# A fused decoder kernel: score steps cut in two, sampling index moved to VectorE, a new order of steps

## The edit

Each score step becomes two steps, `_s` and `_t`, so that the scheduler may put other TensorE work between the passes. When several single banks are open, the scheduler takes the one that has been free longest rather than the one freed last, and prefers one whose neighbour is not open. The sampling index runs on VectorE in nine instructions that round by adding and subtracting 1.5 * 2^23, with a new ScalarE instruction for the second distance. The wide keys and values of a1 are multiplied from 128 rows rather than 64. COST, ARRIVES, WINDOW, LEAD and all of DEFER are new, and with them the order on every engine.

```diff
+STRETCH = S / (S - 1)
+ROUND = 1.5 * 2 ** 23
...
               (f"{l}_s", PE, [f"{l}_kbd"], *([] if l == "a0" else [f"S {l}_s"])),
-              (f"{l}_shift", DVE, [f"{l}_s"]),
+              (f"{l}_t", PE, [f"{l}_s"]),
+              (f"{l}_shift", DVE, [f"{l}_t"]),
...
-    ("g0_index", POOL, ["g0_pos"]),
+    ("g0_index", DVE, ["g0_pos"]),
...
             if takes[0][0] == "M":
-                slots.sort(key=lambda n: n ^ 1 not in open_at)
-            for (kind, use), n in zip(takes, slots[-len(takes):]):
+                slots.sort(key=lambda n: n ^ 1 in open_at)
+            for (kind, use), n in zip(takes, slots[:len(takes)]):
...
-WINDOW = 0
-LEAD = 2075
+WINDOW = 97
+LEAD = 3250
+SECOND_PASS = ("a0_t", "a1_t", "a2_t")
...
-                        mm = pe.matmul(ps[:, (2 + c) * P:(3 + c) * P], W["a1_wk"][:, c * P:(c + 1) * P], latT[t],
+                        mm = pe.matmul(ps[:, (2 + c) * P:(3 + c) * P], whole["a1_wk"][:, c * P:(c + 1) * P], lat_rows[t],
...
-                def strips(l, t, strip):
-
-
-                    for phase in range(2):
-                        for bank in range(2):
-                            mm = strip(phase, bank)
-                        if phase == 0:
-                            first_strips[0] += 1
-                            mm.then_inc(strips_done, 1)
-                            pe.wait_ge(strips_done, first_strips[0])
-                    mm.then_inc(filled(f"{l}_s", t)[0], 1)
+                def strips(l, t, phase, strip):
+
+
+                    if phase == 1:
+                        pe.wait_ge(strips_done, first_passes[l, t])
+                    for bank in range(2):
+                        mm = strip(bank)
+                    if phase == 0:
+                        first_passes[l, t] = len(first_passes) + 1
+                        mm.then_inc(strips_done, 1)
+                    else:
+                        mm.then_inc(filled(f"{l}_s", t)[0], 1)
...
                 def distances(t):
                     act.wait_ge(*done("g0_index", t))
-                    act.activation(dist[t], dist[t], ACT.Abs).then_inc(did["g0_abs"], 1)
+                    d = pw[t][:, 1, :]
+                    act.activation(dist[t][:, 0, :], d, ACT.Abs)
+                    act.activation(dist[t][:, 1, :], d, ACT.Abs, scale=-1.0, bias=1.0).then_inc(did["g0_abs"], 1)
...
+                def sampling_index(t):
+
+                    w = [pw[t][:, i, :] for i in range(3)]
+                    L, Linv, Lpos = (lens[:, i, t:t + 1] for i in range(3))
+                    dve.wait_ge(*done("w_cnc", 0))
+                    dve.wait_ge(*done("g0_pos", t))
+                    link(dve.tensor_scalar(w[0], pos[t], Linv, ROUND, ALU.mult, ALU.add))
+                    link(dve.tensor_scalar(w[0], w[0], ROUND, L, ALU.subtract, ALU.mult))
+                    link(dve.tensor_tensor(w[1], pos[t], w[0], ALU.subtract))
+                    link(dve.tensor_scalar(w[2], w[1], 0.0, Lpos, ALU.is_lt, ALU.mult))
+                    link(dve.scalar_tensor_tensor(out=w[2], in0=w[1], scalar=STRETCH, in1=w[2], op0=ALU.mult, op1=ALU.add))
+                    link(dve.tensor_scalar(w[0], w[2], ROUND - 33.0, ROUND, ALU.add, ALU.subtract))
+                    by_half = lambda a: a.rearrange("p (a n) -> p a n", a=2)
+                    i0 = idx[t][:, :, 0:40]
+                    link(dve.tensor_scalar(i0, by_half(w[0]), -S / 2, S / 2 - 2.0, ALU.max, ALU.min))
+                    dve.tensor_tensor(idx[t][:, :, 40:80], i0, i0, ALU.mult)
+                    dve.scalar_tensor_tensor(out=by_half(w[1]), in0=by_half(w[2]), scalar=-32.5, in1=i0, op0=ALU.add,
+                                             op1=ALU.subtract).then_inc(did["g0_index"], 1)
```

More of the change, by code:

```diff
@@ L304 @@
     "g0_low": 440,
-    "a0_s": 1150,
-    "a2_s": 1150,
-    "a1_s": 1200,
     "a1_kbd": 620,
@@ L311 @@
     "f0_rnorm": 1500,
+    "g0_index": 2250,
+    "g0_abs": 430,
+    "a0_s": 600,
+    "a0_t": 600,
+    "a2_s": 600,
+    "a2_t": 600,
+    "a1_s": 500,
+    "a1_t": 500,
 }
-ARRIVES = {"p_xT": 6600, "w_bias": 80000, "p_sq": 7000, "p_sk": 9500, "p_sel": 8200, "p_wide": 6000, "p_emb": 8500, "w_len": 13000, "c_xT": 11500, "a0_xb": 13000, "a0_v": 13000, "w_qT": 17000}
+ARRIVES = {"p_xT": 6600, "w_bias": 72000,  "p_sq": 7000, "p_sk": 9500, "p_sel": 8200, "p_wide": 6000, "p_emb": 8500, "w_len": 13000, "c_xT": 11500, "a0_xb": 13000, "a0_v": 13000, "w_qT": 17000}
 HOP = {PE: 200, DVE: 140, ACTE: 130, POOL: 60, SP: 100}
@@ L389, in schedule @@
                 ready[u] = max(ARRIVES.get(u[0], 0),
-                               *(done[n] + (0 if steps[n][0] == steps[u][0] else HOP[steps[n][0]]) for n in steps[u][2]))
+                               *(done[n] + (0 if steps[n][0] == steps[u][0] and u[0] not in SECOND_PASS else HOP[steps[n][0]])
+                                 for n in steps[u][2]))
     assert len(done) == len(steps)
@@ L396 @@
 TABLE_LOAD = 1380
-WINDOW = 0
-LEAD = 2075
+WINDOW = 97
+LEAD = 3250
+SECOND_PASS = ("a0_t", "a1_t", "a2_t")
 FIRST = {"r": 2500}
 DEFER = {
[L401 to L404, removed]
[28 rows of a table removed]
+    "p_xT": -18668, "p_xTc": -10338, "p_sq": -10802, "p_sqc": -20740, "p_sk": -22924, "p_skc": -10338,
+    "p_sel": -30000, "p_bias": -30000, "p_biasc": -23405, "p_wide": -30000, "p_emb": -3426, "p_qk": -7336,
+    "p_own": -11294, "r": 4320, "r_ca": 1222, "r_cb": -687, "w_len": 28493, "w_lenT": 12571, "w_css": -8078,
+    "w_cn": 5388, "w_cnT": 28560, "w_cnc": 29011, "w_qT": 17328, "w_qTc": 2121, "w_off": 26912, "w_bias": -3966,
[28 rows of a table added]
 }
@@ L550, in decoder_kernel @@
         latT = [w[0:LAT, 3 * P:4 * P] for w in mix]
+        lat_rows = [w[:, 3 * P:4 * P] for w in mix]
         pw = [w[:, 0:4 * NS].rearrange("p (i n) -> p i n", i=4) for w in mix]
@@ L696, in _ @@
             def _(pe):
-                first_strips = [0]
+                first_passes = {}
                 def turn_inputs(h):
@@ L843, in values @@
                         pe.wait_ge(*done({"a1": "a1_latc", "a2": "c_xTc"}[l], t))
-                    vin = {"a0": xT, "a1": latT, "a2": cT}[l][t]
+                    vin = {"a0": xT, "a1": lat_rows, "a2": cT}[l][t]
                     width = 2 * S if l == "a1" else S
@@ L850, in values, with scores @@
                             mm = pe.matmul(ps[r, b * width:(b + 1) * width], vin[:, b * S:(b + 1) * S],
-                                           W[f"{l}_wv"][:, p * width:(p + 1) * width], start=True, stop=True)
+                                           whole[f"{l}_wv"][:, p * width:(p + 1) * width], start=True, stop=True)
                     mm.then_inc(full, 1)
-                def strips(l, t, strip):
-                    for phase in range(2):
-                        for bank in range(2):
-                            mm = strip(phase, bank)
-                        if phase == 0:
-                            first_strips[0] += 1
-                            mm.then_inc(strips_done, 1)
-                            pe.wait_ge(strips_done, first_strips[0])
-                    mm.then_inc(filled(f"{l}_s", t)[0], 1)
-                def scores(l, t):
-                    if l == "a0":
+                def strips(l, t, phase, strip):
[8 more added lines that the diff above has]
+                        mm.then_inc(filled(f"{l}_s", t)[0], 1)
+                def scores(l, phase, t):
+                    if phase == 1:
+                        pass
+                    elif l == "a0":
                         for u in OWN_Q:
@@ L875, in scores, with strip @@
                     ps, q = slot(f"{l}_s", t), q_own[:, t] if l == "a0" else q_next[t]
-                    def strip(phase, bank):
+                    def strip(bank):
                         g = 2 * bank + phase
@@ L884, in strip, with scores_wide @@
                         return mm
[L886 to L891, removed]
+                    strips(l, t, phase, strip)
+                def scores_wide(phase, t):
+                    if phase == 0:
+                        for half in range(2):
+                            pe.wait_ge(*emptied("a1_s", t, half))
                     pe.wait_ge(*done("a1_kbd", t))
                     ps = slot("a1_s", t)
-                    def strip(phase, bank):
+                    def strip(bank):
                         h = 2 * phase + bank
@@ L903, in strip @@
                         return mm
-                    strips("a1", t, strip)
+                    strips("a1", t, phase, strip)
                 def turn_probs(l, c, t):
@@ L1113, in _ @@
                 for l in ("a0", "a1", "a2"):
-                    run |= {f"{l}_v": lambda t, l=l: values(l, t), f"{l}_s": lambda t, l=l: scores_wide(t) if l == "a1" else scores(l, t),
+                    run |= {f"{l}_v": lambda t, l=l: values(l, t), f"{l}_s": lambda t, l=l: scores_wide(0, t) if l == "a1" else scores(l, 0, t),
```

(25 more changed lines are left out.)

## The program it belongs to

```python
x = _layernorm(x + attn_rel(x))                # a0: 16 heads of 8, relative positions, an inner layer norm
x = _layernorm(x + xattn_sampled(ctx, ctx, x)) # g0: 5 sampled positions per head
x = _layernorm(x + moe_gelu(x))                # f0: 8 experts, top 2
x = _layernorm(x + attn_latent(x))             # a1: 8 heads of 32, keys and values from a rank-64 latent
x = _layernorm(x + xattn(x, ctx, ctx, mask))   # a2: 16 heads of 8
x = _layernorm(x + moe_gated(x))               # f1: 8 experts, top 2
```

```python
loc_x = jnp.mod(ref + off + loc, sign_lens[:, None, None, None])
xg = loc_x / (key_len - 1) * 2.0 - 1.0
ix = ((xg + 1.0) * key_len - 1.0) / 2.0
x0 = jnp.floor(ix)
dx = ix - x0
i0 = x0.astype(jnp.int32)
i1 = i0 + 1
w0 = (1.0 - dx)[..., None]
w1 = dx[..., None]
```

## Baseline

| | before |
|---|---|
| time, median of 3 runs | 382.69 us (382.11 to 382.79) |
| the profiled execution's own time | 382.08 us |
| span of its slowest core (core 3) | 380.2 us |
| TensorE busy | 315.6 us (83%), 5538 instructions |
| TensorE weight loads | 253.0 us (67%) |
| VectorE busy | 250.2 us (66%), 675 instructions |
| ScalarE busy | 251.0 us (66%), 632 instructions |
| GpSimd busy | 234.3 us (62%), 480 instructions |

### One profiled run, no edit

One profiled execution on the slowest core, in us unless ns is written; L12 is line 12 of the kernel. 1 busy time (PEld: TensorE's weight loads), 2 busy tenths in 40 slices (PEclk: granted clock), 3 DMA queues, 4 the chain that ended last, 5 costly groups with the idle time before them and its releaser, 6 DMA issues.

```text
span 380.2 us, 13975 instructions; the slowest of 8 cores (373.3 to 380.2 us)
## 1 busy us (share of the span) xinstructions
PE 315.6 (83%) x5538; PEld 253.0 (67%) x5538; DVE 250.2 (66%) x675; ACT 251.0 (66%) x632; POOL 234.3 (62%) x480
## 2 busy tenths in 40 slices
PE   3898899998888635887799987879999889999883
PEld 2476657857777524776688776757777567787673
DVE  1434578869567991247835498989465999878531
ACT  2433567747986624889689995778657997565322
POOL 1880035488979688668888985741205154787872
PEclk9999999999999955699989998989999999989989
DMA  5232221110100003010102000000000000000000
GB/s 132 90 106 66 70 76 34 41 45 12 36 3 3 3 1 84 2 45 3 43 3 46 3 3 1 2 0 3 2 2 3 2 3 3 2 3 13 16 13 17
DMA packets 13272, 9.82 MB, mean 26 GB/s; under 512 B 1657, under 2 KB 13001, under 8 KB 13210
## 3 DMA queue, kind: packets, MB, share of 16 engines
q1 hardware_dynamic: 13210, 8.94, 9.2%
HBM read 5.29 MB, written 0.52 MB: 15 GB/s over the span
## 4 chain that ended last, share of the span: by engine, by line
PE 36%; DVE 22%; POOL 21%; issue 10%; ACT 6%; DMA 3%; SPq 2%; POOLq 0%; ACTq 0%; DVEq 0%
PE banks L773 4%; POOL rstd L1714 4%; PE banks L881 4%; PE banks L929 3%; PE banks L1094 3%; PE banks L913 3%; PE banks L1025 2%; POOL arena L1761 2%; DMA mask_ss<-in_mask_ss 2%; DVE banks L1460 2%; DVE rmax L1462 2%; DVE stat L1482 2%; PE banks L1010 2%; DVE mix L1547 2%; POOL rstd L1713 1%
## 5 line engine op out<-in xcount | busy, mean ns | idle before, releaser
L1713 POOL TENSOR_SCALAR rstd<-mv 128x1 f32<-128x1 f32 x56 | 12.4, 222 | 57.8 <-DVE mv L1483 55.5
L1025 PE MATMUL banks<-arena 128*64 128x64 bf16 x1920 | 41.1, 204 | 7.6 <-ACT arena L1283 5.0
L1283 ACT ACTIVATE arena<-banks 128x512 bf16<-128x512 f32 x80 | 43.3, 609 | 5.7 <-PE banks L1010 2.7
L1025 PEld LDWEIGHTS banks<-arena 128*64 128x64 bf16 x1920 | 37.8, 119 | 11.6 <-ACT arena L1283 6.5
L1235 ACT ACTIVATE x<-hbuf,mv,rstd 128x128 f32<-128x128 f32 x48 | 23.8, 500 | 18.3 <-POOL mv L1718 18.2
L1714 POOL TENSOR_TENSOR rstd<-rstd,mhalf 128x1 f32<-128x1 f32 x56 | 31.9, 569 | 4.7
L1724 POOL TENSOR_TENSOR slab<-slab,rmax 128x1024 f32<-128x1024 f32 x8 | 15.4, 1925 | 29.5 <-DVE rmax L1462 29.5
L1289 ACT COPY slab<-banks 128x320 f32<-128x320 f32 x64 | 27.0, 438 | 9.3 <-PE banks L1025 8.4
L1010 PE MATMUL banks<-arena,spread 81*128 81x128 f16 x320 | 25.5, 230 | 5.7 <-ACT arena L1271 2.0
L1761 POOL TENSOR_TENSOR arena<-slab,hbuf 128x640 f32<-128x640 f32 x16 | 24.1, 1530 | 7.3 <-ACT slab L1289 6.9
L1220 ACT ACTIVATE slab<-slab 128x1024 f32<-128x1024 f32 (+1 forms) x24 | 22.1, 923 | 8.8 <-DVE slab L1451 3.7
(11 more groups left out here) (239 smaller groups left out, 863.9 us busy)
## 6 DMA issues: line engine op xcount, KB each, us to landing
pack<-in_pack SPq DMA_DIRECT2D x14, 192.0 KB, 2.4
arena<-arena SPq DMA_DIRECT2D x16, 96.0 KB
arena<-arena SPq DMA_DIRECT2D x16, 94.5 KB
x<-in_x SPq DMA_DIRECT2D x2, 256.0 KB, 4.2
slab<-in_ctx SPq DMA_DIRECT2D x1, 512.0 KB, 7.6
out<-x SPq DMA_DIRECT2D x8, 64.0 KB, 1.6
pack<-in_pack SPq DMA_DIRECT2D x1, 464.5 KB, 8.2
spread<-in_spread SPq DMA_DIRECT2D x1, 405.0 KB
```

The lines of the kernel that those rows point to most:

```text
L1025: mm = pe.matmul(ps[b * S:(b + 1) * S, k * 64:(k + 1) * 64], onehot[t][:, n % 4 * NK + k, b * S:(b + 1) * S], rhs, start=(part == 0), stop ...
L1283: act.activation(onehot[t][:, at:at + 4, :].rearrange("p n q -> p (n q)"), ps, ACT.Relu).then_inc(did[f"g0_hot{u}"], 1)
```

## Expected

TensorE, busy 83% of the span, was taken to bound most of the kernel. The sum was 382.7 - 6 (hole) - 5 (passes) + 3 (VectorE) = 374.7, named as 374.5 us, range 366.5 to 381.5 us.

## Measured

Faster: a run takes 3.2% less time than it did.

The kernel after took 370.48 us (median of 4 runs, 369.94 to 371.48) against 382.74 us for the kernel before in the same runs: 12.3 us less, ratio 0.9681 (95% interval 0.9652 to 0.9710).

What follows compares the result with a forecast made beforehand.

Steps and rivals of the forecast that it cites:

- 6 us for this part: Index computation moved from GpSimd to VectorE: 6 us of TensorE's hole at 120 to 160 us expected back, partly as clock.
- GpSimd is the queue that the hole hangs on: At 120 to 160 us, GpSimd, working 32.46 us, was claimed to hold up TensorE, working 23.54 us.
- TensorE's hole at 120 to 160 us: Stretch where TensorE works only 23.54 us at a mean granted clock of 0.72; 6 us expected back.
- The index's 20 us on VectorE: Nine added VectorE instructions per tile, 2.4 to 2.7 us per tile, about 20 us in all; 3 us charged.
- the prediction's 60 us: GpSimd's 17 chained index instructions, at 445 ns each, 7.6 us per tile, some 60 us over 8 tiles.
- The fall to near 180 us: GpSimd's busy time was to drop from 234 to near 180 us once the index left it.
- The 5 us for the split passes: Other matmuls between the two passes of a score step were to fill some 5 us of waits.
- 8.6 us of waits between the passes: Second pass of a score step was said to wait 8.6 us in 16 steps, 0.54 us each.
- The strongest rival: Last 120 us: VectorE's longer queue holds score banks, delaying TensorE; about 391 us, half of it 382; slower had chance 0.10.
- 3 charged to VectorE: Of VectorE's added 20 us, 3 us counted as loss on the path where softmax and the index meet.
- The chances: For the whole kernel: faster 0.85, same 0.05, slower 0.10.
- two gains in plain sight: 6 us from TensorE's hole at 120 to 160 us and 5 us from filling waits between score passes.

## Looking back

### Why the prediction was right, and where steps of it were wrong

Forecast were 374.5 us, with 366.5 to 381.5 as the range; measured were 370.48 us, 12.3 us under the kernel before.

**The main cause is the sampling index on VectorE, in an order fitted to it.** Besides the kernels before and after, five were timed in orders that a search had fitted to each. With the index on GpSimd they took 387.5 us (score passes joined) and 388.8 us (split), both over the kernel before; with it on VectorE 378.4 and 374.5 us (joined, two orders) and 366.2 us (split). With the kernels before and after, all four with the index on VectorE are faster than all three with it on GpSimd. The index is a chain of 17 instructions on GpSimd, 8.2 us from first to last for tile 3 of the kernel before, and nine on VectorE, 2.4 us of work per tile. The gain is there by the end of the sampled block: its last matmul that fetches sampled rows starts at 216.5 us, not 227.6, and what follows is as long as before (151.9 and 152.6 us). The prediction had 6 us for this part.

**That it shows only in a fitted order is shown too.** With the index moved alone and every other step in its old place the kernel took 398.6 us, 17 us more than before. With the index put back on GpSimd in the new order it took 419.3 us, and 437.6 us with the passes joined as well.

**"GpSimd is the queue that the hole hangs on" was a wrong step.** The prediction took GpSimd's 32.5 busy us of 40 and a wait of 6.2 us for the index as the cause of TensorE's hole at 120 to 160 us. The timelines of the kernel before show two ends 1 us apart: the index of tile 3 was ready at 143.84 us, and VectorE had emptied the PSUM bank that the next matmul also needed at 142.83 us. Taking the index off GpSimd in that order could shorten this wait by 1 us, and VectorE's longer queue then held the bank for longer: with the index moved alone TensorE waited 10.2 us there instead of 6.2, and the hole stayed (22.0 us busy of 40, clock 0.74). Each engine works its steps in the written order, so work put ahead delays all that stands behind. The Trainium skill states it as well: in "PSUM — Partial Sum Buffer", section "Engine vs sequencer instructions", the queues of ScalarE, VectorE and GpSimd are "strict FIFO". The trace agrees: in the run with the index moved alone VectorE once stood 14.2 us ahead of one instruction, and went on with it as the next in its order.

**The index's 20 us on VectorE was right, the net cost was half.** Its instructions take 19.3 us, but VectorE's busy time rose by 10.5 us only, as four of its other groups shrank by 8.7 us in all (the inner norm's scaling went from 731 to 340 ns each, three groups on small tiles from 449 to 254, 522 to 367 and 559 to 231 ns), and one grew by 1.5 us. On GpSimd the prediction's 60 us were too high: it took the middle of the shortest and the longest instruction for the mean, and the 17 groups sum to 54.6 us. The fall to near 180 us was right (181.2 us). The Trainium skill, "SBUF — State Buffer", section "SBUF: two separate sides", has an exclusive port pair that a VectorE instruction with two SBUF inputs and a GpSimd instruction that reads SBUF take in turn; the first three of the four groups read two SBUF tiles and fit that. The trace agrees: in the kernel before, the scaling took 2.38 us once, ending at 130.29 us, while a wide GpSimd instruction with two inputs ran until 130.13 us, and 0.32 to 0.35 us in the six tiles without such a neighbour. The fourth group, with one tile as input, behaves alike (1.99 us, ending at 248.99 us, beside a GpSimd instruction that ends at 248.97). The partners are the wide products and subtractions that both kernels have, not the index; how often they meet is the order's doing. No run isolated the port.

**The 5 us for the split passes rested on a misread wait, and what the split is worth came another way.** The prediction counted 8.6 us of waits between the passes. They are waits of the weight loads, which run beside the matmuls; the matmuls themselves were still at work for most of that time. In the kernel before, the 16 matmuls of a score step run on as one piece, and only the load of the second pass stands still:

```profile
62.18 1.41 PE L881 MATMUL banks<-slab 32*64 32x256 f32 x16
```
```profile
62.93 0.21 PEld L881 LDWEIGHTS banks<-slab 32*64 32x64 f32 x8 [0.54 <-PE banks L881]
```

Between the passes the matmuls stood still 0.06 to 0.11 us, 2.2 us over all 24 score steps, so 5 us were not there to be had. Yet with the passes joined again and all else kept, the kernel took 383.4 us, 13 us more: the whole gain gone. TensorE stood still 4.4 us between the passes, and on four cores, the slowest among them, the granted clock also fell to 0.50 somewhere between 230 and 255 us. Those cores had spans of 376.2 to 381.8 us and the four that kept the clock 373.0 to 375.1 us, against 365.5 to 368.4 us in the kernel after. So that fall of the clock is up to 7 us of the loss. Of the other 8 us the waits explain about half, and the rest, TensorE's busy time at a slightly lower clock, is open. That order was made for split passes. In orders fitted to each, the split brought 4.0 to 12.2 us beside the index on VectorE, and nothing beside the index on GpSimd (387.5 and 388.8 us). It is the second part of the gain, not the first.

**The strongest rival did not come.** It had the last 120 us lengthened by VectorE's queue. From the last sampled matmul to the end the two kernels differ by 0.7 us.

**The sum** (6 us for the hole, 5 for the passes, 3 charged to VectorE) was near the measured time in part by luck, as its parts don't add up that way: the hole was given to one queue alone and the passes to waits that TensorE's matmuls hardly had. The parts interact: the split is worth 0 or 4 to 12 us, the index 4 to 23, each by what the other is and by the order it is held against. The chances rested on two gains in plain sight and were right in direction; they said nothing of the order, which was left unpriced and on which both gains hang. What stays open is how much of the 12.3 us is the order's own quality: two orders of one combination differed by 3.9 to 5.5 us. The bank rule and the 128 rows of a1 weren't tried alone; those matmuls took 297 ns each from 64 rows and 275 ns from 128, 0.7 us over all 32 of them.

### What to carry to other kernels

A kernel with written orders on every engine has to be judged with the orders fitted anew: one part changed under an order made for something else cost 13 to 49 us, while the parts together gained 12. And several orders of each combination are needed, since two of them lay up to 5.5 us apart. A wait bears the name of what ended last: before removing that, look when the next condition was met, PSUM banks included (here 1 us earlier). A wait of the weight loads is no wait of the matmuls: ask for the matmuls' own idle time before pricing it (here 2.2 us over 24 score steps, where the weight loads of 16 of them had shown 8.6 us).

### What the runs showed of the hardware

- The clock can fall on some cores and not on others in one execution of one program. With the passes joined, core 3 was busy 4.49 and 3.52 of 5 us in the two stretches ahead of the fall and 4.5 to 4.8 of 5 us at half clock. Core 2 was busy 4.68 and 3.74 us in the same two stretches, with the same waits of 1.06 and 0.20 us, and kept the clock; core 5 kept it after 3.21 us in the second. No row shows what decided it. Averaged over the cores, the granted clock was about 0.95 in the kernel after and 0.93 with the passes joined. The Trainium skill, "TensorE: Matmul & The Clock Gate", section "Part 1: The HAM clock gate", says that the gate follows how busy the engine has been of late; the busy times of these stretches alone don't sort the cores.
- A VectorE instruction can last until a GpSimd instruction beside it ends: 2.38 us in place of 0.34, ending 0.16 us after a GpSimd instruction of 2.40 us.
- The scheduler's total misses the clock, and not by a constant. It stood 32.3 to 33.3 us under the measured time in the kernels before and after and in the fastest one (366.2 less 333.6 is 32.6), but 43.2 and 43.4 us under it in the two fitted kernels with the index on GpSimd, whose cores had granted clocks of 0.876 to 0.923. The joined passes with the index on VectorE lay 43.2 us under it in the first order (fast executions with clocks of 0.900 to 0.954) and 36.1 us in the second (0.925 to 0.966). A search by such a model finds orders that look 6 us better and run 5.5 us slower.
